# Another order of TensorE's work behind the lookups of a recommendation tower

**Profile.** How to read it: one execution, slowest core, us unless ns; L and a number is a source line. 1 busy time by engine, 2 the same in 40 slices (tenths; PEclk the granted TensorE clock), 3 DMA queues, 4 the chain that set the end, 5 groups by cost and what they waited for, 6 DMA issues and landing times.

```text
span 119.0 us, 3550 instructions
## 1 busy us (share of the span) xinstructions
PE 100.2 (84%) x1509; PEld 85.3 (72%) x1509; DVE 70.2 (59%) x147; ACT 71.2 (60%) x143; POOL 58.1 (49%) x63
## 2 busy tenths in 40 slices
PE   0299899997999999999994587993899995596992
PEld 0077678885888888888873477993899995592990
DVE  2563999979939969789001970972487031293210
ACT  5695796899999999991401961930494011295121
POOL 2777777777767777777767777600000000000000
PEclk9999999999999999999999655699999999959999
DMA  2989999998896799212212222100000000000000
GB/s 75 198 306 393 375 299 366 348 249 289 224 286 214 177 375 394 91 44 58 58 50 63 52 50 72 44 22 6 6 0 6 0 0 6 6 0 0 6 0 1
DMA packets 6131, 15.49 MB, mean 130 GB/s; under 512 B 1634, under 2 KB 1634, under 8 KB 5988
## 3 DMA queue, kind: packets, MB, share of 16 engines
q1 hardware_dynamic: 4322, 11.60, 29.4%
q0 software_dynamic: 1792, 3.67, 11.3%
q10 hardware_dynamic: 2, 0.00, 0.0%
HBM read 15.26 MB, written 0.00 MB: 128 GB/s over the span
## 4 chain that ended last, share of the span: by engine, by line
PE 68%; ACT 11%; issue 11%; DMA 6%; SPq 1%; DVE 1%; ACTq 0%; DVEq 0%
PE gram_ps L565 14%; PE gram_ps L567 14%; PE gram_ps L602 11%; PE h_ps L627 10%; PE fill_ps L578 6%; DMA table_sb<-tbl 6%; PE gram_ps L627 3%; PE h_ps L617 3%; PE h_ps L641 3%; ACT table_hi L386 2%; ACT zT L333 2%; ACT zT L329 2%; PE fill_ps L670 2%; PE h_ps L654 2%; ACT onehot L370 1%
## 5 line engine op out<-in xcount | busy, mean ns | idle before, releaser
L300 POOL DMA_INDIRECT gathered<-tbl,ids_sb x56 | 57.3, 1023 | 18.3 <-issue 16.8
L565 PE MATMUL gram_ps<-onehot,table_hi 128*128 128x512 f32 x96 | 40.3, 420 | 2.7 <-DVE table_lo L495 2.3
L567 PE MATMUL gram_ps<-onehot,table_lo 128*128 128x512 f32 x96 | 39.2, 408 | 0.0
L483 DVE TENSOR_SCALAR onehot<-ids_all,rowno 128x1024 fp32r<-128x1024 int32 x39 | 27.3, 759 | 0.0
L565 PEld LDWEIGHTS gram_ps<-onehot,table_hi 128*128 128x128 f32 x96 | 19.1, 199 | 7.8 <-issue 3.9
L567 PEld LDWEIGHTS gram_ps<-onehot,table_lo 128*128 128x128 f32 x96 | 19.1, 199 | 3.8
L602 PE MATMUL gram_ps<-featT 128*32 128x27 f32 x1024 | 13.6, 202 | 9.2 <-issue 8.3
L329 ACT ACTIVATE zT<-gram_ps 32x128 f32<-32x128 f32 x32 | 8.6, 269 | 19.8 <-PE gram_ps L602 19.1
L602 PEld LDWEIGHTS gram_ps<-featT 128*32 128x32 f32 x1024 | 11.7, 117 | 11.5 <-issue 10.1
L449 DVE COPY zT<-gram_ps 32x128 f32<-32x128 f32 x32 | 9.0, 282 | 17.9 <-PE gram_ps L602 17.0
L488 DVE TENSOR_TENSOR table_lo<-table_sb,table_hi 128x1024 fp32r<-128x1024 f32 x11 | 13.4, 1216 | 7.7 <-ACT table_hi L386 7.7
(11 more groups left out here) (50 smaller groups left out, 74.3 us busy)
## 6 DMA issues: line engine op xcount, KB each, us to landing
table_sb<-tbl SPq DMA_DIRECT2D x11, 512.0 KB, 5.0
ids_all<-oh_ids SPq DMA_DIRECT2D x11, 256.0 KB, 4.8
w_inter_sb<-w_inter SPq DMA_DIRECT2D x1, 1024.0 KB, 7.6
gathered<-tbl,ids_sb POOLq DMA_INDIRECT x56, 4.5
table_sb<-tbl SPq DMA_DIRECT2D x2, 256.0 KB, 3.1
w_dense_sb<-w_dense SPq DMA_DIRECT2D x1, 512.0 KB, 5.8
w_sb<-w SPq DMA_DIRECT2D x1, 512.0 KB, 8.5
dense_sb<-dense SPq DMA_DIRECT2D x1, 256.0 KB, 9.0
```

The source lines that it names most:

```text
L300: pool.indirect_dma_start(out=gathered[:, t, pos - FIRST_GATHERED, :], out_offset=None, in_=tables[table], in_offset=bass.IndirectOffsetOn ...
L483: nc.vector.tensor_scalar(onehot[k % 2][:, c:c + 2, :], ids_all[:, k % IDS_BUFS, :, :], rowno[:, c + 1:c + 2], None, ALU.is_equal).then_in ...
L565: nc.tensor.matmul(lookup_ps(k), table_hi[k % SPLIT_BUFS][:, rows], onehot[k % 2][:, c, :], start=(c == 0), stop=False)
L567: last = nc.tensor.matmul(lookup_ps(k), table_lo[k % SPLIT_BUFS][:, rows], onehot[k % 2][:, c, :], start=False, stop=(c == CHUNKS - 1))
```

**Starting point.**

| what | value |
|---|---|
| median of 3 runs | 120.26 us (119.45 to 120.95) |
| the profiled execution, its time | 120.85 us |
| its span, mean granted clock | 119.0 us, 0.943 |
| PE busy | 100.2 us (84%), 1509 matmuls |
| DVE, ACT busy | 70.2 us, 71.2 us |
| products (L602), 1024 matmuls | 13.6 us busy, 8.3 us of waiting for "issue" behind the lookups |
| q8, instruction DMA | 12 packets, 0.20 MB |

**Reference program.**

```python
e = jnp.stack([tbl_0[ids[:, 0]], ..., tbl_25[ids[:, 25]]], axis=1)
combined = jnp.concatenate([dense[:, None, :], e], axis=1)      # 512 x 27 x 128
inter = jnp.einsum('bfd,bgd->bfg', combined, combined)
iu, ju = jnp.triu_indices(27, k=1)
z = jnp.concatenate([dense, inter[:, iu, ju]], axis=1)
h = jnp.concatenate([z, dense], axis=1)                         # 512 x 607
h = jnp.maximum(h @ W_top1 + b_top1, 0.0)                       # 512
h = jnp.maximum(h @ W_top2 + b_top2, 0.0)                       # 256
y = h @ W_top3                                                  # 1
```

**Patch.** TensorE's list behind the lookups is put in another order. Nothing is added or taken away, and no wait of a helper is changed; `layer1_dense` is called for tiles 0 and 1 in two halves, which its parameter `blocks` allows already. ScalarE's and VectorE's lists are changed to match.

```diff
@@ scalar
             products_to_zT(0, 0)
+            fill_to_featT(2, 2)
             products_to_zT(0, 1)
-            fill_to_featT(2, 2)
...
             fill_to_featT(3, 0)
-            hidden2(1)
             fill_to_featT(3, 2)
             products_to_zT(LAST, 0)
             products_to_zT(LAST, 1)
+            hidden2(1)
             hidden2(2)
+            hidden1_last_half()
             first_scores()
-            hidden1_last_half()
             hidden2_last_half()
@@ vector
             fill_to_featT(3, 1)
+            fill_to_featT(3, 3)
             hidden1(2)
-            fill_to_featT(3, 3)
@@ tensor
+            layer1_dense(0, (0, 1))
+            products(0, 0)
+            layer1_dense(0, (2, 3))
+            products(0, 1)
+            layer1_dense(1, (0, 1))
+            products(0, 2)
             fill(2, 0)
-            layer1_dense(0)
-            products(0, 0)
-            products(0, 1)
-            products(0, 2)
             products(0, 3)
             fill(2, 1)
             products(1, 0)
+            fill(2, 2)
             products(1, 1)
-            fill(2, 2)
+            fill(2, 3)
             products(1, 2)
+            layer1_dense(1, (2, 3))
             products(1, 3)
-            fill(2, 3)
-            layer1_dense(1)
             layer1(0, 0)
+            products(2, 0)
             layer1(0, 1)
+            products(2, 1)
             layer1(0, 2)
+            products(2, 2)
             layer1(0, 3)
-            products(2, 0)
-            products(2, 1)
-            products(2, 2)
             products(2, 3)
...
             layer1_dense(2)
             layer1(2, 0)
-            layer1(2, 1)
-            layer1(2, 2)
-            layer1(2, 3)
-            layer2(1)
             fill(3, 2)
             fill(3, 3)
+            layer1(2, 1)
             products(LAST, 0)
+            layer1(2, 2)
             products(LAST, 1)
+            layer1(2, 3)
             products(LAST, 2)
+            layer1_dense(LAST)
             products(LAST, 3)
+            layer2(1)
             layer2(2)
-            layer1_dense(LAST)
-            layer3(0, LAST)
             layer1(LAST, 0)
             layer1(LAST, 1)
+            layer3(0, LAST)
             layer1(LAST, 2)
```

**Predicted.** Behind the lookups TensorE, stopped for instruction batches, sets nearly all of the time. Gains 1.5 + 1 + 2.7 + 0.6 = 5.8 us, less nearly 1 for a lower clock, give 115.3 us, range 112.3 to 118.8.

**Effect.** Change in run time: -4.9%.

| | before | after |
|---|---|---|
| median | 120.24 us (4 runs, 119.45 to 120.95) | 114.25 us (4 runs, 113.89 to 114.73) |
| ratio | | 0.951, 95% interval 0.943 to 0.958 |
| profiled execution, its span | 119.0 us | 112.7 us |
| mean granted clock of that execution | 0.943 | 0.999 |
| TensorE's waits for "issue" behind the lookups | 8.3 us | 3.4 us |

A forecast was written before the change was run, and what follows sets the result against it.

The forecast's parts named there:

- That the stops are a supply of instructions, counted from the start of the program: TensorE behind the lookups: instructions come in batches of 254, every 3.5 to 4.2 us; five stops, 8.3 us.
- The last tile's work: First layer 2, last dense part and last products mixed, second layer 1 moved behind them: 2.7 us gain.
- The front: Behind the lookups: products 0 and 1 gain 1.5 us, products 2 with first layer 0 gain 1 us.
- the products of tiles 0 and 1: Behind the lookups, little other work at hand to alternate: gain 1.5 us, low clock (0.50) there unchanged.
- first layer 0 with the products of tile 2: This stretch took 8.9 us and will take about 8: 1 us gain.
- The end: After the last evictions: last first layer starts at once, layer 3 lies inside it: 0.6 us gain.
- The way to the other side, a lower clock in the thinner mix: 0.50 clock in mix or last evictions: up to 7.5 us more, 122 us; slower by over 2% 0.06.
- the clock term: Over the whole kernel: nearly 1 us taken off the summed gain of 5.8 us for a lower clock.

The follow-up runs named there:

- the kernel that has only the tail's moves: Kernel before with the new order's moves behind second layer 0, first layer 2 and last products each in one piece: 119.67 us beside 121.95.

**Why the prediction was right, and which terms were mis-sized.**

The main cause: behind the lookups TensorE gets its instructions in batches of about 254, one every 3.5 to 4.2 us, and small products (weight load and matmul, 27 columns) use one up in about 1.2 us. Run in one piece they stopped TensorE five times, 8.3 us in all; mixed with first layer blocks, fills and dense parts they stopped it for 3.4 us. The kernel went from 120.24 to 114.25 us.

- **That the stops are a supply of instructions, counted from the start of the program.** It held. With 1.45 us of extra matmuls put inside the products of tile 2 and as much inside those of the last tile, the stops of 2.45 and 1.97 us shrank to 0.44 and 0.65, and the time was 120.64 beside 120.28 us. With 64 more small matmuls far ahead in the program, the stop in tile 2 moved from after 171 to after 107 products, the next one came after 235, and the three stops of tiles 0 and 1 moved by 64 products too. The profile's DMA view fits: behind the lookups (from 58 us on) the queue of kind "instruction" moved 10 packets and 0.16 MB, 16 KB each, and TensorE runs 1,284 matmuls there, 2,568 instructions with their weight loads, ten batches of 254. In eight traces all 40 stops end 2.2 to 2.7 us after such a packet has started. The Trainium skill, page "Runtime: NRT & Kernel Launch", section "Instruction fetch mechanics", says that instructions come in 16 KiB blocks of 256, the next fetched while the current one runs; the traces agree (252 to 256 counted from stop to stop). It also calls this fetch hidden behind the issue rate; here it was not, with 8.3 us of stops.
- **The last tile's work, forecast 2.7 us.** Measured 2.65: from the fills of tile 3 to the end of the last products 10.51 us in place of 13.16. Both parts count alike. With second layers behind the products and the dense part ahead of them, but the last products still in one piece, the stretch took 11.85 us and kept a 2.19 us stop; alternating took off the other 1.3 us.
- **The front, forecast 1.5 us for the products of tiles 0 and 1, 1 us for first layer 0 with the products of tile 2, and nearly 1 taken off the total for a lower clock.** All three terms were mis-sized. Between the two profiled executions the first part went from 17.73 to 14.09 us, 3.6 less, and the second from 9.04 to 8.66, 0.4 less. These stretches scatter: three executions with the old order took 15.95 to 17.73 and 8.08 to 9.84 us, two with the new one 14.09 and 14.37, 8.66 and 9.48. So the first gain is at least 1.6 us, and no gain in the second is shown: with the new order too TensorE stops in both for the next batch.
- **The clock rose instead of falling.** The forecast took the 0.50 clock between 66 and 77 us as given. It came of the old order: the products of tile 0, with their stop of 1.71 us, left TensorE 0.80 us busy of 2 (62 to 64 us), and the clock fell at 66. Such a stretch makes a fall likely, not certain: between 82 and 84 us TensorE was 0.14 us busy, and the clock stayed at 1.00. With 7.3 us of useless matmuls put inside the products of all four tiles, the mean granted clock was 0.984 or more in 10 of 10 runs (before, beside it: 0.957 or less in 12 of 13), and the median was 120.29 us beside 121.95. With the new order it was 0.999 or more in 4 of 4. The price of the low clock itself can be read from rows: the dense part of tile 1 with first layer 0 took 5.81 us in the kernel before, at 0.50 until past 76 us, and 4.56 at 1.00 in the kernel that has only the tail's moves, 1.25 us less. The kernel before took a median of 118.41 us in five runs at 0.985 and 120.56 us in seven at 0.957 or below; these 2.1 us are more than that price, and how much of the rest is the cause of the fall and not its effect (batches further apart leave TensorE thinner) isn't shown. With the clock nearly alike the new order up to second layer 0, and nothing else, gave a ratio of only 0.991 (0.986 to 0.997), about 1 us.
- **The end, forecast 0.6 us.** Measured 0.15. The wait did go: from the last products to the last first layer 5.16 us in place of 6.97. But layer 3, moved inside it, costs 1.38 us there, and the first layer split in two takes 2.05 + 1.98 = 4.03 us in place of 3.77. The evictions took 5.0 us on VectorE, the slower of the two, where the forecast had counted ScalarE's 4.7.
- **The way to the other side, a lower clock in the thinner mix.** It did not happen, since the mix is not thinner: where TensorE was 0.14 us busy of 2 at the worst in the kernel before (82 to 84 us), it is at least 1.02 up to 110 us with the full change. At the last evictions too the clock is 1.00; the kernel before had 0.50 there (104 to 106 us).

So 115.3 us forecast and 114.25 measured, with luck in it: the clock term had the wrong sign, products 0 and 1 gained more than forecast, and two terms came out at less than half (first layer 0 with the products of tile 2 and the end); they partly cancelled. Of the 6.3 us between the two profiled spans 2.65 are the last tile's work, 0.15 the end and 3.5 the part up to first layer 1, net of 0.52 us more up to the end of the lookups. Of these 3.5 us 1.25 are the price of the clock; how the rest divides between order and scatter the runs don't say, as the same order took up to 2.7 us more in one execution than in another.

What stays open: why the same kernel before keeps its clock in some executions and loses it in others, and why a batch takes 3.5 us in one execution and 4.2 in another. The time from an instruction packet to the end of the stop hardly varies (2.2 to 2.7 us), but in the kernel before the next packet started 1.1 us after the end of a stop once the gathers were over and 1.4 to 1.8 us after it while they ran; that the gathers delay it isn't shown. The part up to first layer 1 took 23.85 us in the kernel that has the new order there alone and 22.75 in the full change, with the same instructions.

**What to carry to other kernels.**

Look for "issue" stops within long runs of tiny matmuls, and count instructions between their ends: an equal count points to the supply. Small matmuls added far ahead settle it: if the stops move by as many, the supply is the limit. Then order the work so that every such batch holds some matmuls that take long per instruction, or has fewer instructions. Extra work put into a stop is a cheap trial: if it costs nothing, real work can go there. Compare runs at like clock when judging it. And a low clock in the profile may be a consequence of the order, so don't carry it over to the kernel after.

**What was not expected of the hardware.**

- 7.3 us more TensorE work made the kernel before 1.7 us faster in the median (120.29 beside 121.95 us), since the clock stayed up. Against the one run that kept its clock without it (118.20 us) it was no gain.
- A stop for "issue" ended 2.2 to 2.7 us after a 16 KB packet of the instruction queue had started, in all 40 such stops of the eight traces.
- A low clock costs nothing where TensorE would wait anyway. With the old order at 1.00 from 68 to 72 us the third stop lasted 2.24 us and ended 14.23 us behind the first row after the lookups; at 0.50 it lasted 0.55 us and ended at 14.30. Under the last evictions the kernel before ran at 0.50 and took 6.97 us from the last products to the last first layer; with the stops filled and at 1.00 it took 6.98. Where no wait took it up, in the dense part of tile 1 and first layer 0, it cost 1.25 us.
